# Reordered engine programs and split last stores in a two-layer graph network kernel

**Trace summary.** How to read it: one execution, slowest core, us unless ns; L and a number is a source line. 1 busy time by engine, 2 the same in 40 slices (tenths; PEclk the granted TensorE clock), 3 DMA queues, 4 the chain that set the end, 5 groups by cost and what they waited for, 6 DMA issues and landing times.

```text
span 2136.6 us, 31093 instructions
## 1 busy us (share of the span) xinstructions
PE 1888.0 (88%) x6264; PEld 1039.1 (49%) x6265; DVE 1401.1 (66%) x2948; ACT 1130.5 (53%) x2110; POOL 1574.4 (74%) x1632
## 2 busy tenths in 40 slices
PE   4899989999999999898968889888898888889887
PEld 3555555555555555555534444444444444444443
DVE  5677777777777677676646666666666666666664
ACT  2455555555555555555445545555555554555554
POOL 6777777777777777777467777777777777777773
PEclk9999999999999999999979999999999999999999
DMA  8888888888888888888567777777877777777774
GB/s 249 263 239 250 243 242 244 244 248 243 243 250 241 246 239 244 243 241 243 165 175 232 223 235 230 232 233 225 237 224 233 231 223 238 223 232 227 232 236 133
DMA packets 212721, 495.36 MB, mean 232 GB/s; under 512 B 83565, under 2 KB 83565, under 8 KB 212306
## 3 DMA queue, kind: packets, MB, share of 16 engines
q0 software_dynamic: 129360, 424.14, 66.3%
q1 hardware_dynamic: 83330, 70.93, 11.5%
HBM read 469.34 MB, written 25.60 MB: 232 GB/s over the span
## 4 chain that ended last, share of the span: by engine, by line
PE 33%; DMA 21%; POOL 15%; ACT 11%; issue 10%; DVE 10%; SPq 0%; ACTq 0%; POOLq 0%; DVEq 0%
POOL rows L346 15%; PE psH L472 14%; DMA rows<-z,wsrc 13%; DVE low L728 8%; PE psA L463 8%; ACT high L542 7%; DMA rows<-x,wsrc 7%; PE psA L464 5%; PE psA L467 4%; ACT squares L547 1%; PE psX L503 1%; PE psC L452 1%; ACT aT L564 1%; DVE hot L715 1%; ACT zo L590 1%
## 5 line engine op out<-in xcount | busy, mean ns | idle before, releaser
L728 DVE TENSOR_TENSOR low<-rows,high 128x512 fp32r<-128x512 f32 x1200 | 827.3, 691 | 647.9 <-ACT high L542 643.3
L542 ACT ACTIVATE high<-rows 128x512 fp32r<-128x512 f32 x1200 | 749.0, 629 | 856.6 <-DMA rows<-x,wsrc 421.8
L346 POOL DMA_INDIRECT rows<-z,wsrc x808 | 783.8, 970 | 278.6 <-issue 184.1
L346 POOL DMA_INDIRECT rows<-x,wsrc x808 | 788.4, 976 | 252.7 <-issue 131.8
L463 PE MATMUL psA<-high,hot 128*125 128x512 f32 x1200 | 681.3, 568 | 118.4 <-DVE low L728 102.1
L464 PE MATMUL psA<-low,hot 128*125 128x512 f32 x1200 | 481.3, 401 | 0.0
L463 PEld LDWEIGHTS psA<-high,hot 128*125 128x125 f32 x1200 | 227.3, 189 | 474.6 <-DVE low L728 252.2
L467 PE MATMUL psA<-rows,hot 128*125 128x512 f32 x800 | 433.4, 624 | 10.9 <-DMA rows<-z,wsrc 10.7
L452 PE MATMUL psC<-ones,hot 128*125 128x2 f32 x800 | 357.9, 447 | 75.4 <-DVE low L728 57.2
L472 PE MATMUL psH<-w,aT 128*125 128x512 f32 x800 | 411.8, 598 | 0.7 <-ACT aT L564 0.7
L472 PE MATMUL psH<-w,xT 128*125 128x512 f32 x800 | 411.2, 597 | 0.8 <-ACT xT L556 0.8
(11 more groups left out here) (87 smaller groups left out, 730.6 us busy)
## 6 DMA issues: line engine op xcount, KB each, us to landing
rows<-x,wsrc POOLq DMA_INDIRECT x808, 3.8
rows<-z,wsrc POOLq DMA_INDIRECT x808, 4.8
xT<-xcol SPq DMA_DIRECT2D x50, 250.0 KB, 4.0
xs<-x SPq DMA_DIRECT2D x50, 250.0 KB
z<-zo SPq DMA_DIRECT2D x50, 250.0 KB
xs<-z SPq DMA_DIRECT2D x50, 250.0 KB
out<-zo SPq DMA_DIRECT2D x50, 250.0 KB
w<-wT SPq DMA_DIRECT2D x2, 2048.0 KB, 15.7
```

Of the source, the lines that this page charges most:

```text
L346: pool.indirect_dma_start(rows[:, c, :], None, table[L], bass.IndirectOffsetOnAxis(ap=wsrc[:, column:column + 1], axis=0), engine_sem=s_de ...
L542: act.activation(high[:, i % PARTS, :], rows[:, c, :], ACT.Copy).then_inc(s_high, 1)
L728: v.tensor_tensor(low[:, i % PARTS, :], rows[:, c, :], high[:, i % PARTS, :].bitcast(F32), ALU.subtract).then_inc(s_low, 1)
```

**Old kernel.**

| what | value |
|---|---|
| time, median of 3 runs | 2138.03 us (2137.86 to 2142.63) |
| the profiled execution's own time | 2138.49 us |
| its span | 2136.6 us |
| TensorE (PE) busy | 1888.0 us, 88% |
| VectorE (DVE) busy | 1401.1 us, 66% |
| ScalarE (ACT) busy | 1130.5 us, 53% |
| GpSimd (POOL) busy | 1574.4 us, 74% |
| DMA | 495.36 MB, mean 232 GB/s |

**Computes.**

```python
# layer 0
agg = segment_sum(x[src], dst) / maximum(count, 1)
h = x @ w_self.T + agg @ w_neigh.T + bias
x = layernorm(x + relu(layernorm(h) * gamma + beta))
# layer 1
h = layernorm(x) * gamma + beta
mean = segment_sum(h[src], dst) / maximum(count, 1)
x = layernorm(x + relu(mean @ W_l.T + b_l + h @ W_r.T) + x)
```

**Change tried.** On VectorE, a step's subtraction (`split`), norm and dense work now come ahead of its comparisons (`keys`, `one_hots`), and the second group of comparisons goes from step 2 to step 3. On TensorE, the transposes of a tile's own features in layer 1 go from step 0 of the next period to step 13 of the tile's own. The count, the aggregate, its transposes and their copy move up by one or two steps; the own products go to steps 0, 2, 5, 6 in layer 0 and 2, 3, 5, 6 in layer 1; the mean products go to 8, 10, 11, 12 in both. The scaled copy of a tile's own rows (`C_XR2`) goes from step 11 to 7. The last two stores of each layer are issued as two transfers of 112 and 13 rows. Six gathers in place of four come ahead of a small gather in the prologue.

```diff
-HOT_AT = (14, 2, 6, 9)
+HOT_AT = (14, 3, 6, 9)
 KEY_AT = 13
-EARLY = 4
+EARLY = 6
+STORED = 16 * (NT // 2 + 1)
...
-C_OWNT, C_OWNC, C_OWN = 0, 4, ((0, 2, 3, 5), (5, 6, 8, 10))
-C_CNT, C_RCP, C_AGG, C_AGGT, C_AGGC, C_MEAN = 3, 3, 5, 6, 8, ((10, 11, 12, 13), (11, 12, 13, 14))
-C_XR2 = 11
+C_OWNT, C_OWNC, C_OWN = 13, 1, ((0, 2, 5, 6), (2, 3, 5, 6))
+C_CNT, C_RCP, C_AGG, C_AGGT, C_AGGC, C_MEAN = 2, 2, 4, 4, 7, (8, 10, 11, 12)
+C_XR2 = 7
...
+                def store_last(t, k):
+                    sp.wait_ge(s_z, t + L * T + 1)
+                    for r in (slice(0, 112), slice(112, PN)):
+                        sp.dma_start((z1 if L == 0 else out)[t * PN + r.start:t * PN + r.stop, :], zo[r, k, :]).then_inc(s_st[k], 16)
...
-                store(NT - 2, 0, NT // 2 - 1)
-                store(NT - 1, 1, NT // 2 - 1)
+                store_last(NT - 2, 0)
+                store_last(NT - 1, 1)
...
-                def dense_step(t, k, j, c):
-
-                    n = t + L * T
+                def own_step(t, k, j, c):
+
                     if c == C_OWNT and L == 1:
                         pe.wait_ge(s_xs[k], 16 * (NT // 2) + 16 * (j + 1))
-                        pe.wait_ge(s_aT, n)
+                        pe.wait_ge(s_aT, t + T)
                         for q in range(KC):
                             m = pe.transpose(psX[:, q, 0:PN], xs[0:PN, k, q * 128:(q + 1) * 128], ident[0:PN, 0:PN])
                         m.then_inc(s_xt, 1)
...
                     for c in range(MAIN):
                         if chunks:
                             visit(t, k, c)
+                            own_step(t, k, j, c)
                         if dense:
                             dense_step(t - 1, 1 - k, jp, c)
...
                         if chunks:
-                            if c == KEY_AT:
-                                keys(t + 1, 1 - k, j + k)
-                            if c in HOT_AT:
-                                g = HOT_AT.index(c)
-                                one_hots(t + (g == 0), k if g else 1 - k, g)
                             if c in SPLIT:
                                 split(t, k, c)
                         if norms:
                             norm_step(t - 2, k, j - 1, c)
                         if dense:
                             dense_step(t - 1, 1 - k, c)
+                        if chunks:
+                            if c == KEY_AT:
+                                keys(t + 1, 1 - k, j + k)
+                            if c in HOT_AT:
+                                g = HOT_AT.index(c)
+                                one_hots(t + (g == 0), k if g else 1 - k, g)
```

More of the change, by code:

```diff
@@ L303, in store @@
                     sp.dma_start((z1 if L == 0 else out)[bass.ds(t * PN, PN), :], zo[0:PN, k, :]).then_inc(s_st[k], 16)
+                def store_last(t, k):
+                    sp.wait_ge(s_z, t + L * T + 1)
+                    for r in (slice(0, 112), slice(112, PN)):
+                        sp.dma_start((z1 if L == 0 else out)[t * PN + r.start:t * PN + r.stop, :], zo[r, k, :]).then_inc(s_st[k], 16)
                 if L == 1:
                     for k in range(2):
-                        sp.wait_ge(s_st[k], 16 * (NT // 2))
+                        sp.wait_ge(s_st[k], STORED)
                 with sp.If(flag):
@@ L332, in _ @@
                     store(2 * i - 1, 1, i - 1)
-                store(NT - 2, 0, NT // 2 - 1)
-                store(NT - 1, 1, NT // 2 - 1)
+                store_last(NT - 2, 0)
+                store_last(NT - 1, 1)
             for k in range(2):
-                sp.wait_ge(s_st[k], 16 * NT)
+                sp.wait_ge(s_st[k], 2 * STORED)
                 sp.wait_ge(s_win[k], 64 * (NT // 2 + 1))
@@ L362, in _ @@
                         for k in range(2):
-                            hold(pool, s_st[k], 16 * (NT // 2), s_tick)
+                            hold(pool, s_st[k], STORED, s_tick)
                     hold(pool, s_zero, 16 * (NT + 1) * (L + 1), s_tick)
@@ L380, in _ @@
                     for b in range(2):
-                        pool.wait_ge(s_st[b], 16 * (NT // 2))
+                        pool.wait_ge(s_st[b], STORED)
                 for t in range(NT):
@@ L485, in dense_step @@
                         m.then_inc(s_xt, 1)
+                def dense_step(t, k, j, c):
+                    n = t + L * T
                     if c in C_OWN[L]:
@@ L504, in dense_step @@
                         m.then_inc(s_at, 1)
-                    if c in C_MEAN[L]:
-                        if c == C_MEAN[L][0]:
+                    if c in C_MEAN:
+                        if c == C_MEAN[0]:
                             pe.wait_ge(s_aT, n + 1)
-                        product(n, k, aT, 1, C_MEAN[L].index(c))
+                        product(n, k, aT, 1, C_MEAN.index(c))
                 if L == 1:
@@ L588, in norm_step @@
                         act.wait_ge(s_shift, n + 1)
-                        wait(act, s_st[k], 16 * (j + L * (NT // 2)))
+                        wait(act, s_st[k], 16 * j + L * STORED)
                         act.activation(zo[0:PN, k, :], psH[0:PN, k, :], ACT.Identity, bias=shift[0:PN, :],
```

**Predicted.** GpSimd's gather stream was taken to bound the kernel; gains of 1.3 + 1.3 + 0.9 + 0.8 us in the drains and 3.0 us in the stores summed to 7.3 us, giving 2130.7 us, range 2126.5 to 2135.5.

**Effect.** New time over old: 0.9895, so faster.

The changed kernel took 2112.13 us (median of 4 runs, 2108.63 to 2114.68) against 2137.95 us before (4 runs in that comparison). The medians differ by 26 us, where 7 us were forecast. The ratio over all runs is 0.9895, with a 95% interval from 0.9877 to 0.9913, that is 19 to 26 us. The profiled execution has a span of 2108.2 us, 28.4 us less than the 2136.6 us before. The work of the engines is almost unchanged: VectorE is busy for 1403.6 us (1401.1 before) and TensorE for 1880.8 us (1888.0). GpSimd is busy for 1553.3 us, 21.1 us less than the 1574.4 us before, with the same 1616 gathers of rows.

The account below looks back on a forecast made before the run.

Parts of the forecast that it names:

- what sets the pace: Steady state: GpSimd's gathers bound layer 1 at 1.274 us each, 1,029 us for the layer.
- their new order inside a period should move almost nothing there: Steady state: reordering TensorE, ScalarE and VectorE work within a period was given almost no effect on the gather stream.
- the drains: Behind each layer's last gather: 1.3 and 1.3 us less at layer 1's end, 0.9 and 0.8 us less between layers.
- the wait behind the aggregate's transposes: Between the layers: two own products cover the aggregate's copy and its 0.68 us wait, about 0.8 us less.
- the stores: Last stores of both layers: 112 rows spread more evenly over 16 DMA engines, about 1.5 us gained each; least certain term.
- The way to the other side: Each of 100 periods 0.1 us longer, gathers waiting for free rows: 10 us cost, near 2141 us; slower given 0.04.
- The prologue: Start of the kernel, before the steady state: taken as even, with no gain or loss.

Follow-up runs that it names:

- fillers: One more VectorE instruction behind step 11's subtraction in 96 tiles of the changed kernel: 2109.75 us with one PSUM input, 2141.89 us with both inputs in SBUF.

**Why the prediction was wrong.**

**The main cause.** About three quarters of the gain came from GpSimd's gathers, which one by one became no faster but were lengthened less often. A gather of 128 rows takes 946 ns in the median. If VectorE's subtraction of the low part, which has both inputs in SBUF, is already running when a gather starts and goes on for at least 0.13 us more (a covered start), the gather ends only 0.82 us behind that subtraction. Call what gathers took above 946 ns their excess: it was 43.5 us in the kernel before, 42.1 of them at 169 covered starts (from the 21st gather on), and 22.4 us in the changed kernel, 20.2 of them at 84. That is 21.1 of the 28.4 us by which the profiled span fell. The proof by itself: one more VectorE instruction per tile, of 0.69 us and across a gather's start, left the changed kernel at 2109.75 us with an input in PSUM, and took it to 2141.89 us with both inputs in SBUF.

**Right: what sets the pace.** The prediction held that GpSimd's stream of gathers sets the pace, at 0.970 + 0.304 us each, and that the other engines follow with slack. That holds: in eight kernels the span less the gathers' excess and less the two drains (the times from a layer's last gather to the next layer's first, or to the end) is 2029.6 to 2030.7 us.

**Wrong: "their new order inside a period should move almost nothing there".** This is the step that failed, a term of 0 us that measured 21 us. The prediction took the mean of a layer-1 gather, 0.970 us, as what a gather costs. The median was 0.946 us; the 24 ns between them, 19.4 us over that layer's 808 gathers, were the price of meetings with VectorE, and the order inside a period decides how many there are. The engines had slack for their results, but not for the moment at which the subtraction runs. With only VectorE's order changed the kernel took 2126.62 us against 2134.16 us; with that and the aggregate moved up, so that ScalarE's copy of it no longer stands directly ahead of squares and root, 2111.89 us against 2136.24 us, as fast as the whole change (2112.13 us). Both do the same thing: they bring the subtraction back to where its gather leaves room for it. By these medians the order is worth 7.5 us and the aggregate's move about 17 us on top, from two comparisons on two chips; the excess of the profiled executions fell by 7 us and then by 20 (43.5, 36.4, 16.2 us), that of the order alone being the slowest of its six.

**Right: the drains, with one term too large.** Less work behind the last gather (own transposes and their copy out of it, products done before it) was put at 2.6 us in layer 1 and 1.7 us in layer 0. From the last gather's start to the output being ready the time fell from 24.3 to 22.3 us and from 28.0 to 26.3 us, 2.0 and 1.7 us. One term stands alone in a run: with VectorE's order and the aggregate's move only, the 28.0 us fell to 27.1, where 0.8 us were forecast for the wait behind the aggregate's transposes.

**Right: the stores.** The prediction gave the stores of 112 and 13 rows 3.0 us for both layers, by a more even spread over the DMA engines. From the output to the next load it fell from 4.8 to 3.1 us, and to the end of the span from 4.5 to 2.8 us, 3.3 us in all. In all eight profiled executions the end of the span came 4.5 us after the output with the store in one piece and 2.8 to 2.9 us with it in two. The DMA share of the last store shows the spread, in slices of 0.125 us: mostly two or three tenths of the engines' time before and at most half, and up to nine tenths after.

```profile
DMA  0000000232332251513232323232000000000000
GB/s 0 0 0 0 0 0 0 82 98 66 82 98 66 98 115 49 98 49 82 82 115 98 131 98 147 98 147 82 33 33 0 0 0 0 0 0 0 0 0 0
```

```profile
DMA  0000000000006798999863000000000000000000
GB/s 0 0 0 0 0 0 0 0 0 0 0 0 184 246 307 246 266 328 328 307 246 103 0 0 0 0 0 0 0 0 0 0 0 0 0 0 0 0 0 0
```

(The first is the kernel before, 2132 to 2137 us; the second the changed one, 2105 to 2109 us, with slices of 0.1 us.) The view counts 130 packets before and 154 after, 5 and 29 of them under 512 bytes. The Trainium skill, DMA: Bandwidth & Descriptors, in the section on why a DMA increments its semaphore by 16, says that the number of engines is the largest up to 16 that divides the slowest dimension, which is 5 for 125 rows, 16 for 112 and 13 for 13. The trace agrees: if each engine adds one small packet, 5 and 16 + 13 = 29.

**The way to the other side** was to be gathers waiting for free rows, 10 us in all. They did not: without the one wait between the layers, GpSimd's idle time ahead of layer 1's gathers is 245.9 us both before (278.6 less 32.73) and after (275.3 less 29.39). Ahead of layer 0's it is 254.8 us after and 252.7 before, while the idle time ahead of the small gather of the prologue fell from 2.8 to 0.3 us. The prologue, taken as even, was: the 17th gather starts at 29.80 us before and 29.81 after.

**What stays open.** In layer 1 the changed kernel has 14.6 us of excess and the kernel with VectorE's order and the aggregate's move alone 7.4 us, so the remaining moves (own products and transposes, mean products, the scaled copy at step 7 of the 16 steps of a tile) seem to cost about as much there as the drains give; none of them was tried by itself. The subtractions that cover more starts are those of steps 5, 6 and 8: 21, 15 and 13 starts, against 11, 5 and 4. In 10 of the 13 at step 8, ScalarE's high part came late and straight behind the scaled copy; that this copy is the cause was not tried. How much of the chip's run-to-run spread (2126.32 to 2137.57 us for the kernel before, 19 runs) comes from the number of meetings was not tried either.

**What to carry to other kernels.**

Compare the median of a repeated instruction with its mean: where the pace is set by an engine whose instructions should all be alike, a mean above the median can be a contention that can be moved away, and the trace tells what ran at the start of the long ones. Where GpSimd issues gathers and VectorE works on SBUF, place VectorE's instructions with two SBUF inputs behind a gather's start, so that they end before the next, and let those with an input in PSUM cover the next start. Here moving instructions in time, without shortening one, gave about 21 us. And lateness on one engine (here ScalarE's row of copy, squares and root) can cost through another pair of engines altogether, though all of them have slack.

**What the runs showed of the hardware.**

- A gather of 128 rows by GpSimd takes 946 ns, and is exposed to VectorE only at its start. If a 128x512 float32 subtraction from SBUF runs across its start, it ends 0.82 us behind the subtraction; 946 less 820 says that the subtraction must reach about 126 ns past the start to cost anything, an estimate. In the kernel before, 87 subtractions that ended sooner left their gathers at 955 ns or less. A subtraction that begins 0.2 to 0.9 us behind the start delays nothing and is not delayed (1009 cases before, median 693 ns).
- Where the two begin together it is VectorE's instruction that takes longer: in the kernel before, 17 subtractions began within 30 ns of a gather's start and took 697 to 746 ns where 693 is the median, their gathers at most 949 ns.
- With one input in PSUM the same VectorE instruction covers a gather's start without any effect: 94 of 94 fillers, 228 of 228 full-size comparisons stayed at or below 1060 ns. With both in SBUF 94 of 94 lengthened the gather, to a median of 1253 ns.
- The Trainium skill, SBUF — State Buffer, section Who interferes with whom, says that a VectorE instruction with two SBUF inputs contends with a GpSimd instruction that reads SBUF, and one with at most one SBUF input, outside VectorE's 2-port modes, does not. The two fillers agree, 2141.89 against 2109.75 us. The same page describes the shared pair of ports as held for the whole instruction; for the gathers here the measurement decides otherwise, since 1009 subtractions ran unhindered inside them, at 693 ns.
- A store of 125 rows of 2 KB took 4.5 us from its data being ready to the end of the span (three profiled executions), and one in 112 and 13 rows 2.8 to 2.9 us (five), though a second transfer had to be issued.
